# A cross attention's loop on one core: nine heads of a tile summed by GpSimd and VectorE instead of eight

## The chip, the core and the metric

The kernel runs on one core of a Trainium2 chip. The time is the device time of one execution in microseconds (us); the execution that was profiled is described by a trace of every instruction on each engine. TensorE does the matrix products, VectorE the reductions and small elementwise work, ScalarE the exponentials and copies, GpSimd (POOL in the views) elementwise work that the other two have no time for, SyncE issues the transfers.

## What is computed

A two-layer perceiver block on `x` (2 x 128 x 128, batch x latents x width) with a context of 2 x 2048 x 128. Six residual steps follow one another: an unprojected cross attention, a self attention, a quantised linear layer, a cross attention with 16 heads, a linear attention, and a mixture of experts. The change is in the fourth. What it computes:

```python
q = (queries @ Wq + bq).reshape(N, L, H, D)      # H = 16 heads of D = 8
k = (keys @ Wk + bk).reshape(N, S, H, D)         # keys = values = the context, S = 2048
v = (values @ Wv + bv).reshape(N, S, H, D)
sm = jnp.einsum('nlhd,nshd->nlhs', q, k) / math.sqrt(D)
sm = jax.nn.softmax(sm, axis=1)                  # over the 128 queries l, not over the keys
attn = jnp.einsum('nlhs,nshd->nlhd', sm, v).reshape(N, L, H * D)
return attn @ Wo + bo
```

The softmax runs over the queries. So each key position and head has a maximum and a sum of its own over 128 queries, and a tile of 128 key positions can be finished by itself: its weights are divided by the sum, which is folded into the values (`vs`), and the product is accumulated over the tiles.

## The kernel before

**Tiles and banks.** The 2 x 2048 key positions are 32 tiles of 128 (`TILES`). The key positions lie in the partitions. The 16 heads are four groups of four (`G = 4`, `GH = 4`), and the scores of one group are 4 heads x 128 queries = 512 columns, one bank of PSUM. The banks are counted by k = 4t + g for tile t and group g, and six of them go round (`SBANKS = 6`, bank k % 6). Two banks more hold the result of `apply`.

**The life of one bank k.** TensorE writes the scores (`scores(k)`, line 1302). VectorE takes the maximum of each head over its 128 columns (`maxima(k)`, line 914). TensorE subtracts it in the bank itself by a second matmul (`shift(k)`, line 1309) and signals `d_shifted_ready`. ScalarE takes the exponential out of the bank into `ex` in SBUF. After that `scores(k + 6)` may write the bank: it waits for `d_exp_ready` where k is even, and for `d_exp_sums_ready` where k is odd.

**Two kinds of exponential.** ScalarE's order is `exps(u)`, `exps_heads(u)` for u = 0 to 63, two u for each tile. `exps(u)` (line 683) handles the even bank k = 2u in one instruction of 512 columns, without sums. `exps_heads(u)` (line 692) handles the odd bank k = 2u + 1 in four instructions of 128 columns, each with ScalarE's accumulator, which leaves the head's sum in `z` (and shows as a second instruction, the read of the accumulator). So eight heads of a tile are summed by ScalarE.

**The other eight heads** are summed by GpSimd and VectorE. GpSimd adds the two halves of each head's 128 columns (`half`, line 523), scales the values of the tile before (`scale_values`, `vs`, line 516), and adds the halves again (`quart`, line 530). VectorE reduces the remaining 32 columns of each head (`sums`, line 919) and takes the reciprocal of all sixteen sums (`sums_reciprocal`, `rz`, line 932).

**The order on each engine** is written by hand, and each engine works its list in order. TensorE's list for tile t is

```python
shift(4 * t)
scores(4 * t + 3)
shift(4 * t + 1)
scores_if_any(4 * t + 4)
if t >= ALAG:
    apply(t - ALAG)
scores_if_any(4 * t + 5)
shift(4 * t + 2)
scores_if_any(4 * t + 6)
shift(4 * t + 3)
```

with `ALAG = 3`. `apply(t)` (line 1321) is eight products of the values with `ex`, sixteen matmul rows in the trace. VectorE's list for tile t is three maxima, the sums of tile t - 2, the fourth maximum, the reciprocal of tile t - 2. After the last tile TensorE runs `apply(29)`, `apply(30)`, the output projection of batch 0, and `apply(31)`.

**Ahead of the loop** the queries of each group are projected and spread into `qst` (lines 655, 903, 908, 504 and 1282), group after group.

Of the kernel before, what the change touches and what calls it, by code (L numbers as in the profile page):

```python
# [19 lines left out]
G = 4  # L20
GH = H // G
# [40 lines left out]
def perceiver(nc, a, out):  # L62
    with ExitStack() as ctx:
        def sb(name, shape, dt=F32):
            return ctx.enter_context(nc.sbuf_tensor(name, shape, dt))
# [4 lines left out]
        PS = ctx.enter_context(nc.psum_tensor("PS", [128, 8, 512], F32))  # L70
# [25 lines left out]
        wxq = sb("wxq", [D, G, G, 32])  # L96
# [27 lines left out]
        arena = sb("arena", [128, 2 * B * S])  # L124
# [4 lines left out]
        ex = arena[:, 0:ESLOTS * 8 * T].rearrange("p (n g h t) -> p n g h t", n=TSLOTS, g=G, h=GH)  # L129
# [21 lines left out]
        ehi = sb("ehi", [128, G, B * T], F32R)  # L151
        vcol_odd = sb("vcol_odd", [128, G])
        qsel = sb("qsel", [128, B, G, T], F32R)
        kst = sb("kst", [128, KPAIRS, 2 * G, 128], F32R)
        mD = sb("mD", [128, MSLOTS, GH], F32R)
        half = sb("half", [128, 2, 2, GH, T // 2])
        quart = sb("quart", [128, TSLOTS, 2, GH, T // 4])
        z = sb("z", [128, TSLOTS, G, GH])
        rz = sb("rz", [128, TSLOTS, G, GH])
        vs = sb("vs", [128, TSLOTS, G, 32])  # L160
        otmp = sb("otmp", [128, GH, T])
# [254 lines left out]
        def _(gp):  # L416
# [82 lines left out]
            layer_norm(3)  # L499
            bias_values(1)  # L500

            for g in range(G):
                gp.wait_ge(d_q_parts_ready, g + 1)
                nc.gpsimd.tensor_scalar(qst[:, 0, g, 3, :], qsel[:, 0, g, :].bitcast(F32), mask4[:, 3:4], None,
                                        ALU.mult).then_inc(d_queries_pool_ready, 1)

# [13 lines left out]

            for t in range(TILES - 1):
                gp.wait_ge(d_exp_ready, 2 * t + 2)
                nc.gpsimd.tensor_tensor(half[:, t % 2, :, :, :], ex[:, t % TSLOTS, 0:G:2, :, 0:T // 2],  # L523
                                        ex[:, t % TSLOTS, 0:G:2, :, T // 2:T], ALU.add).then_inc(d_halves_ready, 1)
                if t >= 1:
                    scale_values(t - 1)
                gp.wait_ge(d_halves_ready, t + 1)
                if t >= TSLOTS:
                    gp.wait_ge(d_sums_ready, t - TSLOTS + 1)
                nc.gpsimd.tensor_tensor(quart[:, t % TSLOTS, :, :, :], half[:, t % 2, :, :, 0:T // 4],  # L530
                                        half[:, t % 2, :, :, T // 4:T // 2], ALU.add).then_inc(d_quarters_ready, 1)
                if t in V_BIAS_TILES:
                    bias_values(4 + V_BIAS_TILES.index(t))
            scale_values(TILES - 2)
# [7 lines left out]
        def _(act):  # L542
# [45 lines left out]
            def a_probsT(b, i):  # L588
# [22 lines left out]
                                 bias=vcol[:, V_K0:V_K0 + 1]).then_inc(b_k_ready, 1)  # L611
# [38 lines left out]
            v_copy(3)  # L650
            act.wait_ge(consts_dve_ready, 3)

            def queries_high(g):
                act.wait_ge(d_q_psum_ready, g + 1)
                nc.scalar.activation(ehi[:, g, :], PS[:, g, 0:B * T], ACT.Identity, bias=vcol_odd[:, g:g + 1],
                                     scale=oddq[:, 0:1]).then_inc(d_q_high_ready, 1)

            def spread_queries(g):
                act.wait_ge(d_q_parts_ready, g + 1)
                nc.scalar.activation(qst[:, 0, g, 2, :], qsel[:, 0, g, :].bitcast(F32),  # L660
                                     ACT.Copy, scale=mask4[:, 2:3]).then_inc(d_queries_act_ready, 1)

# [13 lines left out]

            def exps(u):
                t, k = u // 2, 2 * u
                act.wait_ge(d_shifted_ready, k + 1)
                if t >= TSLOTS:  # L680
                    act.wait_ge(d_applied, t - TSLOTS + 1)
                    act.wait_ge(d_quarters_ready, t - TSLOTS + 1)
                nc.scalar.activation(ex[:, t % TSLOTS, k % G, :, :].rearrange("p h t -> p (h t)"), PS[:, k % SBANKS, :],  # L683
                                     ACT.Exp, scale=SCALE).then_inc(d_exp_ready, 1)

            def exps_heads(u):
                t, k = u // 2, 2 * u + 1
                act.wait_ge(d_shifted_ready, k + 1)
                if t >= TSLOTS:
                    act.wait_ge(d_rsums_ready, t - TSLOTS + 1)  # L690
                for h in range(GH):
                    last = nc.scalar.activation(ex[:, t % TSLOTS, k % G, h, :], PS[:, k % SBANKS, T * h:T * h + T],  # L692
                                                ACT.Exp, scale=SCALE,
                                                accum_out=z[:, t % TSLOTS, k % G, h:h + 1])
                last.then_inc(d_exp_sums_ready, 1)

            for u in range(UNITS):
# [47 lines left out]
        def _(dve):  # L745
# [152 lines left out]
            for b in range(B):  # L898
                add_next_bias(3, b, RB_XO)
            v.tensor_scalar(vcol_odd[:, :], vcol[:, V_XQ:V_XQ + G], oddq[:, 0:1], None, ALU.mult).then_inc(consts_dve_ready, 1)  # L900
            for g in range(G):
                dve.wait_ge(d_q_high_ready, g + 1)
                v.scalar_tensor_tensor(qsel[:, :, g, :], PS[:, g, 0:B * T].rearrange("p (b t) -> p b t", b=B),
                                       vcol[:, V_XQ + g:V_XQ + g + 1],
                                       ehi[:, g, :].bitcast(F32).rearrange("p (b t) -> p b t", b=B),
                                       ALU.add, ALU.subtract).then_inc(d_q_parts_ready, 1)
                dve.wait_ge(d_q_parts_ready, g + 1)
                v.tensor_tensor(qst[:, 0, g, 0:2, :], qsel[:, 0, g:g + 1, :].bitcast(F32).broadcast_to([128, 2, T]),
                                mask4[:, 0:2, None].broadcast_to([128, 2, T]), ALU.mult).then_inc(d_queries_dve_ready, 1)
            def maxima(k):  # L910
# [5 lines left out]

            def sums(t):
                dve.wait_ge(d_quarters_ready, t + 1)
                v.tensor_reduce(z[:, t % TSLOTS, 0:G:2, :], quart[:, t % TSLOTS, :, :, :], AX.X, ALU.add).then_inc(d_sums_ready, 1)  # L919

            def last_sums(t):
                for n in range(2):
                    dve.wait_ge(d_exp_ready, 2 * t + n + 1)
                    last = v.tensor_reduce(z[:, t % TSLOTS, 2 * n, :], ex[:, t % TSLOTS, 2 * n, :, :], AX.X, ALU.add)
                last.then_inc(d_sums_ready, 1)

            def sums_reciprocal(t):
# [108 lines left out]
        def _(pe):  # L1036
# [239 lines left out]
            pe.wait_ge(v_rows_ready, 2)  # L1276
            values(4)
            pe.wait_ge(xnT_ready, 6)
            for g in range(G):
                if g == 2:  # L1280
                    pe.wait_ge(x_bias_ready, 3 * B)
                mm(PS[:, g, 0:B * T], wxq[:, g, :, :].rearrange("d c r -> d (c r)"), xf, start=True, stop=True).then_inc(d_q_psum_ready, 1)
            pe.wait_ge(v_rows_ready, 4)
            values(5)
            values(6)

            def scores(k):
                t, g = k // G, k % G
                if k < G:
                    pe.wait_ge(d_queries_dve_ready, g + 1)  # L1290
                    pe.wait_ge(d_queries_act_ready, g + 1)
                    pe.wait_ge(d_queries_pool_ready, g + 1)
                    pe.wait_ge(d_q_parts_ready, g + 1)
# [221 lines left out]
```

## Time and profile before

| | us |
|---|---|
| median of 3 runs (220.55 to 220.80) | 220.74 |
| the profiled execution's own time | 220.74 |
| its span, first to last instruction | 219.0 |
| busy TensorE (matmul) / VectorE / ScalarE / GpSimd | 207.9 / 166.8 / 152.1 / 112.3 |
| maxima, 128 of 672 ns | 82.9 |
| exponentials of 512 columns, 64 of 767 ns | 49.1 |
| exponentials of one head, 256 of 460 ns | 78.2 |
| `half`, 31 of 1281 ns | 39.7 |
| `quart`, 31 of 729 ns | 22.6 |

The durations of one engine overlap: an instruction starts before the one ahead of it has been written out, so a sum of durations is more than the time that the engine needs, and the distance from start to start is what an instruction costs a full engine. "Idle before" counts only time in which nothing at all was running on the engine. TensorE's weight load (PEld) has a row of its own and runs under the matmul ahead of it; a weight load that starts late shows what TensorE waited for. The times in the trace count from the start of the span; all starts below are on that clock.

### The profile page before, as it was taken

What the parts mean: (1) busy time and instruction counts of PE and PEld (TensorE: products, weight loads), DVE (VectorE), ACT (ScalarE), POOL (GpSimd) and SP (SyncE); (2) the same over time, 40 slices, a digit from 0 to 9 for tenths busy, and PEclk for the clock granted to TensorE, in tenths of its full rate; (3) what the DMA queues carried; (4) which work ended last, traced back from release to release, by engine and by line L of the source; (5) the groups of instructions that cost most, each with busy time, mean ns of one, the idle gap of its engine ahead of it and who ended that gap; (6) DMA issues with size and microseconds to landing.
All of it is one profiled execution on the core that took longest, in us unless ns stands there. A gap on an engine that the chain in (4) does not pass through costs nothing.

```text
span 219.0 us, 5202 instructions
## 1 busy us (share of the span) xinstructions
PE 207.9 (95%) x1680; PEld 141.3 (65%) x1680; DVE 166.8 (76%) x385; ACT 152.1 (69%) x684; POOL 112.3 (51%) x168
## 2 busy tenths in 40 slices
PE   7999999999999899999999999999998899999795
PEld 6569962674886465556655566655645569678595
DVE  3385866569469989999999999999985376563583
ACT  2256167529589999999999999999991156264220
POOL 4770038101558689989898777887772250100000
PEclk9999999999999999999999999999999999999999
DMA  5945018915911344496978323330000000018600
GB/s 133 337 114 115 11 53 249 238 44 165 289 30 24 94 124 110 110 224 155 214 155 239 95 78 99 97 97 3 1 4 0 0 3 3 0 35 219 138 0 24
DMA packets 38488, 22.58 MB, mean 103 GB/s; under 512 B 4889, under 2 KB 37310, under 8 KB 38334
## 3 DMA queue, kind: packets, MB, share of 16 engines
q1 hardware_dynamic: 38318, 22.20, 39.1%
q8 instruction: 13, 0.21, 0.4%
q14 instruction: 13, 0.11, 0.2%
q10 hardware_dynamic: 144, 0.07, 0.1%
HBM read 17.63 MB, written 4.36 MB: 100 GB/s over the span
## 4 chain that ended last, share of the span: by engine, by line
PE 46%; POOL 31%; issue 10%; ACT 8%; DMA 2%; DVE 2%; POOLq 0%; SPq 0%; DVEq 0%; ACTq 0%
POOL half L523 15%; POOL quart L530 9%; POOL vs L516 5%; PE PS L1459 3%; PE PS L1450 3%; PE PS L1113 3%; PE PS L1078 3%; PE PS L1451 3%; PE PS L1045 3%; PE PS L1212 3%; ACT arena L692 2%; PE PS L1056 2%; DMA cx<-in_ctx_dram 2%; PE PS L1065 2%; PE PS L1387 2%
## 5 line engine op out<-in xcount | busy, mean ns | idle before, releaser
L914 DVE TENSOR_REDUCE mD<-PS 128x4 fp32r<-128x512 f32 x128 | 82.9, 672 | 3.9 <-PE PS L1302 2.3
L692 ACT ACTIVATE arena<-PS 128x128 f32<-128x128 f32 x256 | 78.2, 460 | 0.0
L692 ACT ACTIVATION_READ_ACCUMULATOR arena<-PS 128x1 f32 x256 | 73.8, 394 | 0.0
L1302 PE MATMUL PS<-qst,kst 128*128 128x512 f32 x128 | 55.3, 434 | 1.6 <-ACT arena L692 1.0
L683 ACT ACTIVATE arena<-PS 128x512 f32<-128x512 f32 x64 | 49.1, 767 | 0.0
L523 POOL TENSOR_TENSOR half<-arena 128x512 f32<-128x512 f32 x31 | 39.7, 1281 | 13.9 <-ACT arena L683 13.6
L1309 PE MATMUL PS<-mD,minus_r 128*128 128x512 f32 x128 | 43.6, 380 | 0.0
L1302 PEld LDWEIGHTS PS<-qst,kst 128*128 128x128 f32 x128 | 23.9, 187 | 24.0 <-issue 9.9
L1321 PE MATMUL PS<-arena,vs 128*32 128x256 f32 x512 | 34.3, 385 | 0.8 <-POOL vs L516 0.8
L433 POOL TENSOR_TENSOR rstd<-mv,mhalf 128x1 f32<-128x1 f32 x12 | 6.6, 554 | 38.8 <-DVE mv L758 38.5
L1309 PEld LDWEIGHTS PS<-mD,minus_r 128*128 128x128 f32 x128 | 24.0, 188 | 3.5 <-DVE mD L914 0.8
L1321 PEld LDWEIGHTS PS<-arena,vs 128*32 128x32 f32 x512 | 13.4, 109 | 14.7 <-issue 7.4
L530 POOL TENSOR_TENSOR quart<-half 128x256 f32<-128x256 f32 x31 | 22.6, 729 | 0.1
L732 ACT ACTIVATE arena<-PS,vcol 128x256 f32<-128x256 f32 (+1 forms) x17 | 8.0, 473 | 11.6 <-PE PS L1451 11.4
L516 POOL TENSOR_TENSOR vs<-big,rz 128x128 f32<-128x128 f32 x32 | 13.0, 407 | 4.7 <-DVE rz L932 1.8
L1009 DVE SCALAR_TENSOR_TENSOR arena<-PS,vcol,arena 128x256 f32<-128x256 f32 (+1 forms) x17 | 8.2, 484 | 8.8 <-ACT arena L732 8.7
L495 POOL TENSOR_TENSOR big<-big,rowb 128x512 f32<-128x512 f32 x8 | 10.2, 1276 | 6.8 <-ACT big L564 6.8
L919 DVE TENSOR_REDUCE z<-quart 128x8 f32<-128x256 f32 x31 | 12.7, 410 | 0.7 <-POOL quart L530 0.7
L546 ACT COPY xnT<-PS 128x128 f32<-128x128 f32 x10 | 2.3, 267 | 11.6 <-PE PS L1042 11.5
L478 POOL TENSOR_TENSOR vm<-v,onesm 128x128 f32<-128x128 f32 x16 | 6.7, 449 | 6.7 <-DVE v L866 3.4
L1450 PE MATMUL PS<-xnT,cxT 128*128 128x256 f32 x32 | 9.8, 389 | 0.0
L1459 PE MATMUL PS<-wd,arena 128*128 128x128 f32 x64 | 8.3, 278 | 1.5 <-DVE arena L1017 1.4
(212 smaller groups left out, 338.2 us busy)
## 6 DMA issues: line engine op xcount, KB each, us to landing
kst<-kscr SPq DMA_DIRECT2D x64, 128.0 KB, 2.8
kscr<-khi SPq DMA_DIRECT2D x8, 256.0 KB, 3.2
kscr<-arena SPq DMA_DIRECT2D x8, 256.0 KB, 3.5
big<-wscr SPq DMA_DIRECT2D x2, 640.0 KB, 8.6
cx<-in_ctx_dram SPq DMA_DIRECT2D x4, 256.0 KB, 4.8
cx<-in_ctx_dram SPq DMA_DIRECT2D x1, 1024.0 KB, 8.1
big<-wscr SPq DMA_DIRECT2D x2, 256.0 KB, 4.0
wxq<-in_L_xattn_Wq_dram SPq DMA_DIRECT2D x4, 64.0 KB, 4.2
```

Source lines behind the costliest of these rows:

```text
L516: nc.gpsimd.tensor_tensor(vs[:, t % TSLOTS, :, :].rearrange("p g (h d) -> p (g h) d", h=GH), vx[:, t // NT, t % NT, :].rearrange("p (h d) ...
L523: nc.gpsimd.tensor_tensor(half[:, t % 2, :, :, :], ex[:, t % TSLOTS, 0:G:2, :, 0:T // 2], ex[:, t % TSLOTS, 0:G:2, :, T // 2:T], ALU.add). ...
L530: nc.gpsimd.tensor_tensor(quart[:, t % TSLOTS, :, :, :], half[:, t % 2, :, :, 0:T // 4], half[:, t % 2, :, :, T // 4:T // 2], ALU.add).the ...
L683: nc.scalar.activation(ex[:, t % TSLOTS, k % G, :, :].rearrange("p h t -> p (h t)"), PS[:, k % SBANKS, :], ACT.Exp, scale=SCALE).then_inc( ...
L692: last = nc.scalar.activation(ex[:, t % TSLOTS, k % G, h, :], PS[:, k % SBANKS, T * h:T * h + T], ACT.Exp, scale=SCALE, accum_out=z[:, t % ...
L914: v.tensor_reduce(mD[:, k % MSLOTS, :], PS[:, k % SBANKS, :].rearrange("p (h t) -> p h t", h=GH), AX.X, ALU.max).then_inc(d_max_ready, 1)
L919: v.tensor_reduce(z[:, t % TSLOTS, 0:G:2, :], quart[:, t % TSLOTS, :, :, :], AX.X, ALU.add).then_inc(d_sums_ready, 1)
L1302: mm(PS[:, k % SBANKS, :], kst[:, t // 2 % KPAIRS, G * (t % 2) + g, :], qst[:, t // NT, g, :, :].rearrange("p h t -> p (h t)"), start=True ...
L1309: mm(PS[:, k % SBANKS, :], minus_r[:, :], mD[:, k % MSLOTS, :, None].broadcast_to([128, GH, T]), start=False, stop=True, skip_group_check= ...
L1321: last = mm(PS[32 * g:32 * g + 32, 6 + t // NT, 2 * T * part:2 * T * part + 2 * T], vs[:, t % TSLOTS, g, :], ex[:, t % TSLOTS, g, 2 * part ...
L1450: mm(PS[0:rows, n % FBANKS, 0:B * T], lg_, xf, start=True, stop=True)
L1459: last = mm(PS[:, 6 + b, 0:D], hidden[:, n, T * b:T * b + T] if n else hidden[0:I, 0, T * b:T * b + T], wd[:, n - 1, :] if n else wds[:, : ...
```

## The change

Nine heads of a tile are summed by GpSimd and VectorE, seven by ScalarE's accumulator. For that the groups are computed in the order 0, 3, 1, 2 (`GROUP`), so that heads 0 to 8 lie side by side in `ex`. Banks 4t and 4t + 1 hold groups 0 and 3 and are treated as before. Banks 4t + 2 and 4t + 3 hold groups 1 and 2: one exponential of 640 columns reads all of the first and the first head of the second, and three instructions with the accumulator follow for the other three heads. `half`, `quart`, the reduction behind them and `last_sums` take nine heads. The semaphore that each instruction raises is unchanged, and so are the orders of the lists above.

```diff
+GROUP = [0, 3, 1, 2]
+SUMMED = 9
...
-        half = sb("half", [128, 2, 2, GH, T // 2])
-        quart = sb("quart", [128, TSLOTS, 2, GH, T // 4])
+        ex_heads = arena[:, 0:ESLOTS * 8 * T].rearrange("p (n h t) -> p n h t", n=TSLOTS, h=H)
+        half = sb("half", [128, 2, SUMMED, T // 2])
+        quart = sb("quart", [128, TSLOTS, SUMMED, T // 4])
         z = sb("z", [128, TSLOTS, G, GH])
+        z_heads = z[:, :, :, :].rearrange("p n g h -> p n (g h)")
...
             for t in range(TILES - 1):
                 gp.wait_ge(d_exp_ready, 2 * t + 2)
-                nc.gpsimd.tensor_tensor(half[:, t % 2, :, :, :], ex[:, t % TSLOTS, 0:G:2, :, 0:T // 2],
-                                        ex[:, t % TSLOTS, 0:G:2, :, T // 2:T], ALU.add).then_inc(d_halves_ready, 1)
+                summed = ex_heads[:, t % TSLOTS, 0:SUMMED, :]
+                nc.gpsimd.tensor_tensor(half[:, t % 2, :, :], summed[:, :, 0:T // 2],
+                                        summed[:, :, T // 2:T], ALU.add).then_inc(d_halves_ready, 1)
...
             def exps(u):
                 t, k = u // 2, 2 * u
-                act.wait_ge(d_shifted_ready, k + 1)
+                heads = (0, GH) if u % 2 == 0 else (GH, SUMMED)
+                act.wait_ge(d_shifted_ready, k + 1 if u % 2 == 0 else k + 2)
...
-                nc.scalar.activation(ex[:, t % TSLOTS, k % G, :, :].rearrange("p h t -> p (h t)"), PS[:, k % SBANKS, :],
+                nc.scalar.activation(ex_heads[:, t % TSLOTS, heads[0]:heads[1], :].rearrange("p h t -> p (h t)"),
+                                     PS[:, k % SBANKS:k % SBANKS + 2, :].rearrange("p n c -> p (n c)")[:, 0:T * (heads[1] - heads[0])],
                                      ACT.Exp, scale=SCALE).then_inc(d_exp_ready, 1)
 
             def exps_heads(u):
                 t, k = u // 2, 2 * u + 1
+                g = GROUP[k % G]
                 act.wait_ge(d_shifted_ready, k + 1)
...
-                for h in range(GH):
-                    last = nc.scalar.activation(ex[:, t % TSLOTS, k % G, h, :], PS[:, k % SBANKS, T * h:T * h + T],
+                for h in range(u % 2, GH):
+                    last = nc.scalar.activation(ex[:, t % TSLOTS, g, h, :], PS[:, k % SBANKS, T * h:T * h + T],
                                                 ACT.Exp, scale=SCALE,
-                                                accum_out=z[:, t % TSLOTS, k % G, h:h + 1])
+                                                accum_out=z[:, t % TSLOTS, g, h:h + 1])
...
             def sums(t):
                 dve.wait_ge(d_quarters_ready, t + 1)
-                v.tensor_reduce(z[:, t % TSLOTS, 0:G:2, :], quart[:, t % TSLOTS, :, :, :], AX.X, ALU.add).then_inc(d_sums_ready, 1)
+                v.tensor_reduce(z_heads[:, t % TSLOTS, 0:SUMMED], quart[:, t % TSLOTS, :, :], AX.X, ALU.add).then_inc(d_sums_ready, 1)
...
             def scores(k):
-                t, g = k // G, k % G
+                t, i = k // G, k % G
+                g = GROUP[i]
```

The rest of the diff runs the four projections of the queries ahead of the loop in the same order of groups (bank and semaphore count by place, weights and bias by group), and makes `quart` and `last_sums` take nine heads.

## Rows read from the trace of the kernel before

**Rows 1.** The page: busy us and instructions of each engine; the chain, by engine and line.
```profile
PE 207.9 (95%) x1680; PEld 141.3 (65%) x1680; DVE 166.8 (76%) x385; ACT 152.1 (69%) x684; POOL 112.3 (51%) x168
...
POOL half L523 15%; POOL quart L530 9%; POOL vs L516 5%; PE PS L1459 3%; PE PS L1450 3%; PE PS L1113 3%; PE PS L1078 3%; PE PS L1451 3%; PE PS L1045 3%; PE PS L1212 3%; ACT arena L692 2%; PE PS L1056 2%; DMA cx<-in_ctx_dram 2%; PE PS L1065 2%; PE PS L1387 2%
```
**Rows 2.** Windows: busy us (instructions) of each engine, granted clock, DMA share, GB/s.
```profile
0.00:5.50 5.50, 3.90 (x20) 3.71 (x20) 2.16 (x9) 1.28 (x1) 2.43 (x14) 1.00 0.53 133
...
81.00:160.00 79.00, 79.00 (x626) 47.71 (x625) 75.92 (x157) 79.00 (x473) 66.43 (x83) 1.00 0.48 119
```
**Rows 3.** The page's costliest groups: busy, mean ns of one, idle before it.
```profile
L914 DVE TENSOR_REDUCE mD<-PS 128x4 fp32r<-128x512 f32 x128 | 82.9, 672 | 3.9 <-PE PS L1302 2.3
L692 ACT ACTIVATE arena<-PS 128x128 f32<-128x128 f32 x256 | 78.2, 460 | 0.0
...
L683 ACT ACTIVATE arena<-PS 128x512 f32<-128x512 f32 x64 | 49.1, 767 | 0.0
L523 POOL TENSOR_TENSOR half<-arena 128x512 f32<-128x512 f32 x31 | 39.7, 1281 | 13.9 <-ACT arena L683 13.6
...
L530 POOL TENSOR_TENSOR quart<-half 128x256 f32<-128x256 f32 x31 | 22.6, 729 | 0.1
...
L516 POOL TENSOR_TENSOR vs<-big,rz 128x128 f32<-128x128 f32 x32 | 13.0, 407 | 4.7 <-DVE rz L932 1.8
...
L919 DVE TENSOR_REDUCE z<-quart 128x8 f32<-128x256 f32 x31 | 12.7, 410 | 0.7 <-POOL quart L530 0.7
```
**Rows 4.** Timeline of tiles 17 to 19: start, duration, engine, line, count.
```profile
120.57 0.73 ACT L683 ACTIVATE arena<-PS 128x512 f32<-128x512 f32 x1
...
121.06 0.40 ACT L692 ACTIVATE arena<-PS 128x128 f32<-128x128 f32 x1
...
121.35 0.19 PEld L1302 LDWEIGHTS PS<-qst,kst 128*128 128x128 f32 x1
...
121.81 1.07 PE L1321 MATMUL PS<-arena,vs 128*32 128x256 f32 x16
...
122.06 0.76 ACT L683 ACTIVATE arena<-PS 128x512 f32<-128x512 f32 x1
...
122.81 0.50 PE L1302 MATMUL PS<-qst,kst 128*128 128x512 f32 x1
...
123.14 0.38 PE L1309 MATMUL PS<-mD,minus_r 128*128 128x512 f32 x1
...
123.56 0.78 ACT L683 ACTIVATE arena<-PS 128x512 f32<-128x512 f32 x1
123.58 0.59 PE L1309 MATMUL PS<-mD,minus_r 128*128 128x512 f32 x2
...
124.45 0.19 PEld L1302 LDWEIGHTS PS<-qst,kst 128*128 128x128 f32 x1 [0.17 <-issue]
...
126.21 0.38 PE L1309 MATMUL PS<-mD,minus_r 128*128 128x512 f32 x1
...
126.62 0.75 ACT L683 ACTIVATE arena<-PS 128x512 f32<-128x512 f32 x1
126.65 0.59 PE L1309 MATMUL PS<-mD,minus_r 128*128 128x512 f32 x2
```
**Rows 5.** Waits from 90 to 160 us: engine, line, releaser, total, times, longest.
```profile
DVE mD L914 <- PE PS L1302: 1.7, 10, 0.2
```
**Rows 6.** Groups of ScalarE ahead of the loop: busy, mean ns of one, idle.
```profile
L629 ACT ACTIVATE arena<-PS 128x512 f32<-128x512 f32 x8 | 4.1, 602 | 2.4 <-PE PS L1172 2.4
...
L585 ACT ACTIVATE arena<-PS,nmax 128x2048 f32<-128x2048 f32 x2 | 3.9, 1972 | 0.0
```
**Rows 7.** Timeline at the loop's first tile with an `apply`, and at its end.
```profile
78.07 0.73 ACT L683 ACTIVATE arena<-PS 128x512 f32<-128x512 f32 x1
...
159.98 0.78 ACT L683 ACTIVATE arena<-PS 128x512 f32<-128x512 f32 x1
...
164.59 1.07 PE L1321 MATMUL PS<-arena,vs 128*32 128x256 f32 x16 [0.84 <-POOL vs L516]
```

More of the change, by code:

```diff
@@ L500, in _ @@
             bias_values(1)
-            for g in range(G):
-                gp.wait_ge(d_q_parts_ready, g + 1)
+            for i, g in enumerate(GROUP):
+                gp.wait_ge(d_q_parts_ready, i + 1)
                 nc.gpsimd.tensor_scalar(qst[:, 0, g, 3, :], qsel[:, 0, g, :].bitcast(F32), mask4[:, 3:4], None,
@@ L529, in _ @@
                     gp.wait_ge(d_sums_ready, t - TSLOTS + 1)
-                nc.gpsimd.tensor_tensor(quart[:, t % TSLOTS, :, :, :], half[:, t % 2, :, :, 0:T // 4],
-                                        half[:, t % 2, :, :, T // 4:T // 2], ALU.add).then_inc(d_quarters_ready, 1)
+                nc.gpsimd.tensor_tensor(quart[:, t % TSLOTS, :, :], half[:, t % 2, :, 0:T // 4],
+                                        half[:, t % 2, :, T // 4:T // 2], ALU.add).then_inc(d_quarters_ready, 1)
                 if t in V_BIAS_TILES:
@@ L651, in _, with queries_high, spread_queries @@
             act.wait_ge(consts_dve_ready, 3)
-            def queries_high(g):
-                act.wait_ge(d_q_psum_ready, g + 1)
-                nc.scalar.activation(ehi[:, g, :], PS[:, g, 0:B * T], ACT.Identity, bias=vcol_odd[:, g:g + 1],
+            def queries_high(i):
+                g = GROUP[i]
+                act.wait_ge(d_q_psum_ready, i + 1)
+                nc.scalar.activation(ehi[:, g, :], PS[:, i, 0:B * T], ACT.Identity, bias=vcol_odd[:, g:g + 1],
                                      scale=oddq[:, 0:1]).then_inc(d_q_high_ready, 1)
-            def spread_queries(g):
-                act.wait_ge(d_q_parts_ready, g + 1)
+            def spread_queries(i):
+                g = GROUP[i]
+                act.wait_ge(d_q_parts_ready, i + 1)
                 nc.scalar.activation(qst[:, 0, g, 2, :], qsel[:, 0, g, :].bitcast(F32),
@@ L900, in _ @@
             v.tensor_scalar(vcol_odd[:, :], vcol[:, V_XQ:V_XQ + G], oddq[:, 0:1], None, ALU.mult).then_inc(consts_dve_ready, 1)
-            for g in range(G):
-                dve.wait_ge(d_q_high_ready, g + 1)
-                v.scalar_tensor_tensor(qsel[:, :, g, :], PS[:, g, 0:B * T].rearrange("p (b t) -> p b t", b=B),
+            for i, g in enumerate(GROUP):
+                dve.wait_ge(d_q_high_ready, i + 1)
+                v.scalar_tensor_tensor(qsel[:, :, g, :], PS[:, i, 0:B * T].rearrange("p (b t) -> p b t", b=B),
                                        vcol[:, V_XQ + g:V_XQ + g + 1],
@@ L906, in _ @@
                                        ALU.add, ALU.subtract).then_inc(d_q_parts_ready, 1)
-                dve.wait_ge(d_q_parts_ready, g + 1)
+                dve.wait_ge(d_q_parts_ready, i + 1)
                 v.tensor_tensor(qst[:, 0, g, 0:2, :], qsel[:, 0, g:g + 1, :].bitcast(F32).broadcast_to([128, 2, T]),
@@ L923, in last_sums @@
                     dve.wait_ge(d_exp_ready, 2 * t + n + 1)
-                    last = v.tensor_reduce(z[:, t % TSLOTS, 2 * n, :], ex[:, t % TSLOTS, 2 * n, :, :], AX.X, ALU.add)
+                    heads = slice(0, GH) if n == 0 else slice(GH, SUMMED)
+                    last = v.tensor_reduce(z_heads[:, t % TSLOTS, heads], ex_heads[:, t % TSLOTS, heads, :], AX.X, ALU.add)
                 last.then_inc(d_sums_ready, 1)
@@ L1278, in _ @@
             pe.wait_ge(xnT_ready, 6)
-            for g in range(G):
-                if g == 2:
+            for i, g in enumerate(GROUP):
+                if i == 2:
                     pe.wait_ge(x_bias_ready, 3 * B)
-                mm(PS[:, g, 0:B * T], wxq[:, g, :, :].rearrange("d c r -> d (c r)"), xf, start=True, stop=True).then_inc(d_q_psum_ready, 1)
+                mm(PS[:, i, 0:B * T], wxq[:, g, :, :].rearrange("d c r -> d (c r)"), xf, start=True, stop=True).then_inc(d_q_psum_ready, 1)
             pe.wait_ge(v_rows_ready, 4)
@@ L1287, in scores @@
             def scores(k):
-                t, g = k // G, k % G
+                t, i = k // G, k % G
+                g = GROUP[i]
                 if k < G:
[L1290 to L1293, printed above, removed]
+                    pe.wait_ge(d_queries_dve_ready, i + 1)
+                    pe.wait_ge(d_queries_act_ready, i + 1)
+                    pe.wait_ge(d_queries_pool_ready, i + 1)
+                    pe.wait_ge(d_q_parts_ready, i + 1)
                 if k == G:
```

## Prediction

> **What bounds the kernel now.** The page comes first [rows 1]: TensorE's matmul row is busy in 207.9 of 219.0 us, more than any other. That row is modelled and the share is a mean over stages, so the stage that changes has to be looked at by itself. In the loop's stretch from 81 to 160 us [rows 2] TensorE and ScalarE are busy without a gap (79.00 of 79), VectorE in 75.92, GpSimd in 66.43; three engines could be the bound, and busy shares can't say which. The chain of waits puts most of the loop on GpSimd's `half`, `quart` and `vs` [rows 1]. I don't follow it: a tile of GpSimd is 1281 + 729 + 407 ns = 2.42 us [rows 3], a tile takes 3.03 us (below), and `half` sat idle for 13.9 us in all before it started, nearly all for ScalarE [rows 3]. GpSimd waits for the loop, not the loop for GpSimd. VectorE waited for its scores in ten short waits of 1.7 us together in 70 us [rows 5]; it is nearly full.
>
> What decides is the timeline of three tiles [rows 4]. Take the even bank k = 70 = 4 * 17 + 2. Its exponential starts at 120.57 and lasts 0.73, to 121.30. At 121.35 TensorE's weight load for `scores(76)` starts: that bank is bank 70's, and it had to wait for this exponential. `apply(15)` follows at 121.81, `scores(77)` at 122.81, `shift(74)` at 123.14, which ends at 123.14 + 0.38 = 123.52. The exponential of bank 74 starts at 123.56, 0.04 later. So ScalarE waits for that shift, and the shift stands in TensorE's list behind a scores matmul that waits for ScalarE's exponential one tile earlier. This is a closed loop of one tile: 0.73 (exponential) + 0.05 (to the weight load) + 2.17 (121.35 to 123.52, TensorE's list) + 0.04 = 2.99, which is what the two starts are apart. The next turn, with `shift(78)` from 126.21 to 126.59: 0.78 + 0.11 + 2.14 + 0.03 = 3.06 (123.56 to 126.62). From 78.07 to 159.98 [rows 7] there are 27 tiles in 81.91 us, 3.034 each. TensorE's list is full too (its matmuls follow each other at the pace of their columns), and ScalarE's issue needs 0.49 + 1.00 in half a tile (120.57, 121.06, 122.06 in rows 4), 2.98 in a tile. The three limits lie within 0.1 us of each other. The loop of exponential, scores and shift is the one that closes in each tile.
>
> **The change, part by part.**
>
> *One head moves from the accumulator to the plain exponential.* A head with accumulator costs ScalarE 0.25 from start to start (four in 1.00 [rows 4]). The same 128 columns in a longer exponential cost, by the slope between 512 columns (602 ns) and 2048 columns (1972 ns) [rows 6], 1370 / 1536 = 0.89 ns a column, 0.11 us. The saving is 0.14 us of ScalarE in a tile, whose own need falls from 2.98 to 2.84. It is worth something only if ScalarE's issue is the bound.
>
> *The 640-column exponential needs two shifts.* It waits for `shift(4t + 3)` where the old one waited for `shift(4t + 2)`. In TensorE's list, which isn't changed, `scores(4t + 6)` stands between them. In tile 18 the second shift starts at 123.58 (the first of the two in that row) against 123.14 for the first one: it ends 0.44 later, at 123.96. Before, this second shift was just in time for the heads behind the exponential, so there is no slack to take it from. And TensorE can't have done it earlier: behind the wait for the exponential of the tile before stand `scores`, `apply`, `scores`, both shifts, all in one queue.
>
> *It also holds its banks longer.* `scores(4t + 8)` waits for the end of this exponential, which has 128 columns more.
>
> So the loop after the change is: the exponential of 640 columns, the signal, TensorE's list from the weight load of `scores(4t + 8)` to the end of the second shift, the signal. TensorE's part is 121.35 to 123.96 = 2.61 in tile 18 and 124.45 to 126.65 + 0.38 = 127.03, 2.58, in tile 19 [rows 4]. The signals are 0.05 and 0.11, and 0.04. The exponential: today's 0.73 to 0.78 are so long because ScalarE is behind with its writes; with nothing ahead of it 512 columns take 602 ns [rows 6]. In the new loop ScalarE needs 2.84 and is idle for half a microsecond before each long exponential, so I take 0.60 + 0.11 = 0.71. That gives 0.71 + 0.05 + 2.61 + 0.04 = 3.41 and 0.71 + 0.11 + 2.58 + 0.04 = 3.44, mean 3.425. For 27 tiles 92.5 us in the place of 81.91: 10.6 us more. The ends for this term: with the 128 columns free, 0.60 and 0.05, a turn is 3.30 and the term 27 * 3.30 - 81.9 = 7.2; with today's backlog kept, 0.78 + 0.11 + 0.11 + 2.61 + 0.04 = 3.65 and 16.6.
>
> *The start of the loop.* Tiles 0 to 2 have no `apply`, so TensorE's part is about 1 us shorter (121.81 to 122.81), ScalarE sets the pace, and the saving counts: 2 * 0.14 = 0.3 us earlier at tile 2. The first turn with `apply` then costs 3.43 and a backlog of some 0.1, against 3.1 before: together 0.2 later. Ends: 0 and 0.5.
>
> *The end.* TensorE's list for tile 31 has no `scores(128)`, so the turn from tile 30 to 31 is free again. Before, `apply(30)` starts at 164.59, 4.61 after the exponential at 159.98 [rows 7]. After, the way there leads through GpSimd: 0.71, `half` 1.42, `vs` 0.41, `quart` 0.80, `sums` 0.44, the reciprocal and `vs` again some 0.65, signals 0.2: 4.6. I take 0, with ends of -0.3 and +0.3.
>
> *Nine heads on GpSimd and VectorE.* GpSimd's slope is (1281 - 729) / 256 = 2.16 ns an element [rows 3]; 64 more in `half` and 32 more in `quart` are 0.14 and 0.07, so a tile is 2.63 of 3.43: hidden, with more room than before. In the loop `apply` uses `vs` three tiles later, which leaves room for the four value biases too. If that cover were gone it would be 0.2 a tile. VectorE's `sums`: (672 - 410) / 256 = 1.02 ns an element, 0.03 a tile, hidden for the same reason; uncovered it is 1 us.
>
> *The order of the groups.* The same four projections, spreads and waits, with other indices: 0. No transfer moves, and no instruction is added ahead of the loop.
>
> The sum is 10.6 + 0.2 = 10.8 us on an execution of 220.74 (span 219.0 and 1.74 around it), which is the median as well: 231.5.
>
> **Rivals.**
>
> *The saving on ScalarE is what counts, faster.* For it: ScalarE has no gap from 81 to 160 us [rows 2]. It holds if ScalarE's start at 123.56 came out of its own queue and only by chance 0.04 after the shift's end. Then a tile would fall until the next engine is full: VectorE, 75.92 / 79 of 3.03 = 2.91, so 31 * 0.12 = 3.7 us less at most; with TensorE's list of 2.99 1.2 less. I take 218.5. And the start at 123.56 is only 1.50 behind that at 122.06, 0.01 more than ScalarE's queue alone would give. Against it: the turn to 126.62 is 3.06, 0.08 more than ScalarE needs, and there again ScalarE starts 0.03 behind the end of the shift [rows 4]. The rule of the Trainium skill, Perfetto Trace Analysis, section Identifying the Most-Contended Engine, points this way: relieve the engine with the highest occupancy first, which here is ScalarE. The same page, section Optimizing Scalar/DVE Operations, says that larger operations help a saturated engine, but that where Scalar isn't saturated and causes bubbles on others "breaking up instructions may allow work to be completed sooner"; by that half the change goes the wrong way. No sum above uses either.
>
> *The backlog stays.* If the long exponential keeps lasting as today's do, 0.76 + 0.11, a turn is 3.58, and the time 220.7 + 27 * 3.58 - 81.9 + 0.2 = 235.7.
>
> *A shorter turn.* If TensorE, after waiting, closes up its list (its weights lie ready, the changes between full and quarter tiles of the array are hidden), a turn may be 3.2: 220.7 + 86.4 - 81.9 = 225.2. In turns that waited longer (0.11) TensorE's part was only 0.03 shorter, which speaks against much of this.
>
> *The clock.* TensorE would idle for half a microsecond in each turn. If its granted clock fell from 1.00 (2.4 GHz) to 0.50, its 2.6 us in a turn would double: some 70 us more. But from 0 to 5.5 us it was busy for only 3.90 of 5.50 at a granted 1.00 [rows 2].
>
> **How the numbers follow.** The forecast has 0.81, faster 0.05, the backlog 0.09, the shorter turn 0.04, the clock 0.01. From no change one can tell about 0.2%, 0.44 us. Inside the forecast a turn of 3.34 to 3.55 gives 229.2 to 234.9; I take 229.0 to 235.0, which leaves out the rivals and the tails of the forecast. Slower: 0.95; of the faster case 0.01 falls within 0.2%, so faster 0.04 and same 0.01.
>
> **What would show it.** Right: in the loop the 640-column exponentials start 3.4 us apart, each 0.04 behind the end of `shift(4t + 3)`; ScalarE is idle about 0.5 us before each, with TensorE's L1309 as releaser; the weight load of `scores(4t + 8)` starts 0.05 to 0.11 after the exponential's end; the exponential lasts near 0.71; GpSimd idles more before `half` than today; the clock is 1.00. Wrong: ScalarE still without gaps, tiles of 3.0 us or less, or a turn in which VectorE's maxima or GpSimd's `vs` end last.

## The result and the profile after

The changed kernel takes 231.15 us (median of four runs, 231.04 to 231.22) where the kernel before takes 220.74: a ratio of 1.0477, 95% interval [1.0463, 1.0491]. The forecast was 231.5, in a range of 229.0 to 235.0. The profiled execution took 231.15 as well, with a span of 229.4, so 10.4 us more from the first to the last instruction. Of all the executions behind the times in this document, one, of the last experiment's kernel, took 694.40 us where its five others took 219.09 to 220.02; it is left out, and what held it is not known.

From the page of the changed kernel: busy time of the engines, the clock by slices, and the groups that answer to [rows 1] and [rows 3].

```profile
PE 214.0 (93%) x1680; PEld 141.4 (62%) x1680; DVE 167.9 (73%) x385; ACT 150.3 (66%) x620; POOL 117.6 (51%) x168
...
PEclk9999999999999999999999999999999999999999
...
L924 DVE TENSOR_REDUCE mD<-PS 128x4 fp32r<-128x512 f32 x128 | 82.6, 671 | 13.0 <-PE PS L1314 13.0
...
L702 ACT ACTIVATE arena<-PS 128x128 f32<-128x128 f32 x224 | 60.2, 310 | 0.0
L528 POOL TENSOR_TENSOR half<-arena 128x576 f32<-128x576 f32 x31 | 44.0, 1418 | 21.8 <-ACT arena L691 21.8
...
L691 ACT ACTIVATE arena<-PS 128x512 f32<-128x512 f32 x64 | 42.8, 668 | 11.7 <-PE PS L1321 11.7
...
L535 POOL TENSOR_TENSOR quart<-half 128x288 f32<-128x288 f32 x31 | 24.7, 796 | 0.1
...
L929 DVE TENSOR_REDUCE z<-quart 128x9 f32<-128x288 f32 x31 | 13.8, 445 | 1.1 <-POOL quart L535 1.1
```

TensorE has the same 1680 matmuls and no less clock; its busy time has grown by 6.1 us with the same work: the row is modelled, and it counts the whole 0.38 us of a matmul behind which the next one starts late, against 0.22 where they follow each other. ScalarE has 32 heads with accumulator fewer. What is new stands behind the bars: the maxima are preceded by 13.0 us of idle time where it was 3.9 [rows 3], `half` by 21.8 where it was 13.9, and the plain exponentials, which had no idle time at all ahead of them, by 11.7 us, ended by L1321, the shift. `half` grew to 1418 ns and `quart` to 796, as nine heads against eight would have it.

The stretch from 81 to 160 us (busy us of TensorE, weight loads, VectorE, ScalarE, GpSimd; clock), against [rows 2]:

```profile
81.00:160.00 79.00, 74.96 (x556) 42.69 (x555) 68.31 (x139) 69.07 (x370) 63.65 (x74) 1.00 0.49 118
```

ScalarE was busy in all 79.00 us and is now busy in 69.07. All four engines have room and none is the bound, which points to a closed chain. The waits from 90 to 160 us name its links (engine and line, what it waited for, total, times, longest), against [rows 5]:

```profile
POOL half L528 <- ACT arena L691: 14.8, 18, 0.9
...
DVE mD L924 <- PE PS L1314: 9.8, 21, 0.5
ACT arena L691 <- PE PS L1321: 8.4, 20, 0.5
...
PEld PS L1314 <- ACT arena L691: 4.8, 10, 0.5
```

The timeline of one tile (start, duration, engine, line), against [rows 4]:

```profile
122.53 0.70 ACT L691 ACTIVATE arena<-PS 128x640 f32<-128x640 f32 x1 [0.38 <-PE PS L1321]
...
123.35 0.19 PEld L1314 LDWEIGHTS PS<-qst,kst 128*128 128x128 f32 x1 [0.55 <-issue]
...
123.38 0.47 PE L1314 MATMUL PS<-qst,kst 128*128 128x512 f32 x1 [0.22 <-ACT arena L691]
...
123.78 1.07 PE L1333 MATMUL PS<-arena,vs 128*32 128x256 f32 x16
...
124.79 0.50 PE L1314 MATMUL PS<-qst,kst 128*128 128x512 f32 x1
...
125.12 0.38 PE L1321 MATMUL PS<-mD,minus_r 128*128 128x512 f32 x1
...
125.33 0.39 PE L1314 MATMUL PS<-qst,kst 128*128 128x512 f32 x1
...
125.56 0.59 PE L1321 MATMUL PS<-mD,minus_r 128*128 128x512 f32 x2
...
125.98 0.70 ACT L691 ACTIVATE arena<-PS 128x640 f32<-128x640 f32 x1 [0.45 <-PE PS L1321]
...
126.74 0.19 PEld L1314 LDWEIGHTS PS<-qst,kst 128*128 128x128 f32 x1 [0.49 <-ACT arena L691]
```

The 640-column exponential starts at 122.53 and ends at 123.23. The weight load of `scores(4t + 8)` starts at 123.35 (the view puts its wait down to "issue", but that of the matmul behind it, at 123.38, to this exponential), `apply` at 123.78, `scores(4t + 9)` at 124.79, `shift(4t + 6)` at 125.12, `scores(4t + 10)` at 125.33, `shift(4t + 7)` at 125.56; it ends at 125.94, and the next 640-column exponential starts at 125.98, after 0.45 us in which ScalarE had nothing to do. That is the turn: 0.70 + 0.12 + 2.59 + 0.04 = 3.45. In the next one the weight load comes 0.06 behind the exponential (126.68 to 126.74), and the turn is 3.38.

The two ends of the loop, against [rows 7]:

```profile
78.21 0.70 ACT L691 ACTIVATE arena<-PS 128x640 f32<-128x640 f32 x1 [0.46 <-PE PS L1321]
...
170.32 0.70 ACT L691 ACTIVATE arena<-PS 128x640 f32<-128x640 f32 x1 [0.38 <-PE PS L1321]
...
174.96 1.07 PE L1333 MATMUL PS<-arena,vs 128*32 128x256 f32 x16 [0.95 <-POOL vs L520]
```

From 78.21 to 170.32 are 27 turns of 3.412, 92.11 us, where 81.91 stood. `apply(30)` starts 4.64 behind the exponential (4.61 before). 10.20 in the turns, 0.14 ahead of them, 0.03 behind: 10.4, the whole difference of the spans. The 0.14 is itself a difference: tiles 0 to 2 and the first turn with `apply` took 0.26 longer (9.26 against 9.00), and the loop began 0.12 earlier.

### The profile page after: what moved, and what is told of

It is laid out like the page before. It is cut to its first block, busy times and chain, and to the rows that moved or that the text cites. A ratio compares the mean times of both kernels' runs of the same rounds, so it can differ in the third digit from the quotient of the medians.

```text
span 229.4 us, 5138 instructions
## 1 busy us (share of the span) xinstructions
PE 214.0 (93%) x1680; PEld 141.4 (62%) x1680; DVE 167.9 (73%) x385; ACT 150.3 (66%) x620; POOL 117.6 (51%) x168
## 4 chain that ended last, share of the span: by engine, by line
PE 44%; POOL 29%; issue 15%; ACT 7%; DMA 2%; DVE 1%; POOLq 0%; SPq 0%; DVEq 0%; ACTq 0%
POOL half L528 12%; POOL quart L535 9%; POOL vs L520 5%; PE PS L1462 3%; PE PS L1471 3%; PE PS L1124 3%; PE PS L1089 3%; PE PS L1463 3%; PE PS L1056 3%; PE PS L1223 2%; PE PS L1067 2%; ACT arena L702 2%; PE PS L1076 2%; DMA cx<-in_ctx_dram 2%; PE PS L1084 2%
## 5 line engine op out<-in xcount | busy, mean ns | idle before, releaser
L1314 PE MATMUL PS<-qst,kst 128*128 128x512 f32 x128 | 56.8, 446 | 5.7 <-ACT arena L691 2.9
L702 ACT ACTIVATE arena<-PS 128x128 f32<-128x128 f32 x224 | 60.2, 310 | 0.0
L528 POOL TENSOR_TENSOR half<-arena 128x576 f32<-128x576 f32 x31 | 44.0, 1418 | 21.8 <-ACT arena L691 21.8
L702 ACT ACTIVATION_READ_ACCUMULATOR arena<-PS 128x1 f32 x224 | 53.3, 244 | 0.0
L691 ACT ACTIVATE arena<-PS 128x512 f32<-128x512 f32 x64 | 42.8, 668 | 11.7 <-PE PS L1321 11.7
L1321 PE MATMUL PS<-mD,minus_r 128*128 128x512 f32 x128 | 43.6, 380 | 0.0
L1321 PEld LDWEIGHTS PS<-mD,minus_r 128*128 128x128 f32 x128 | 24.0, 188 | 5.5 <-issue 0.4
L535 POOL TENSOR_TENSOR quart<-half 128x288 f32<-128x288 f32 x31 | 24.7, 796 | 0.1
L929 DVE TENSOR_REDUCE z<-quart 128x9 f32<-128x288 f32 x31 | 13.8, 445 | 1.1 <-POOL quart L535 1.1
```

The lines of the kernel that those rows point to most:

```text
L528: nc.gpsimd.tensor_tensor(half[:, t % 2, :, :], summed[:, :, 0:T // 2], summed[:, :, T // 2:T], ALU.add).then_inc(d_halves_ready, 1)
L535: nc.gpsimd.tensor_tensor(quart[:, t % TSLOTS, :, :], half[:, t % 2, :, 0:T // 4], half[:, t % 2, :, T // 4:T // 2], ALU.add).then_inc(d_q ...
L691: nc.scalar.activation(ex_heads[:, t % TSLOTS, heads[0]:heads[1], :].rearrange("p h t -> p (h t)"), PS[:, k % SBANKS:k % SBANKS + 2, :].re ...
L702: last = nc.scalar.activation(ex[:, t % TSLOTS, g, h, :], PS[:, k % SBANKS, T * h:T * h + T], ACT.Exp, scale=SCALE, accum_out=z[:, t % TSL ...
L929: v.tensor_reduce(z_heads[:, t % TSLOTS, 0:SUMMED], quart[:, t % TSLOTS, :, :], AX.X, ALU.add).then_inc(d_sums_ready, 1)
L1321: mm(PS[:, k % SBANKS, :], minus_r[:, :], mD[:, k % MSLOTS, :, None].broadcast_to([128, GH, T]), start=False, stop=True, skip_group_check= ...
```

## Experiments

All times below are medians; the kernel before was run beside them, at 220.81 us for the first four and 220.85 us for the last three. "Turn" is the mean distance between the exponentials of banks 4t + 2 from tile 3 to tile 30 in the trace.

**The wait alone.** The kernel before, eight heads and 512 columns, but ScalarE waits for both shifts:

```diff
 def exps(u):
     t, k = u // 2, 2 * u
-    act.wait_ge(d_shifted_ready, k + 1)
+    act.wait_ge(d_shifted_ready, k + 1 if u % 2 == 0 else k + 2)
```

> The kernel before with one edit: the plain exponential of bank 4t + 2 (512 columns, eight heads summed outside ScalarE as before) waits for both shifts of the pair. Theory (the closed turn of exponential, scores, apply, scores, two shifts): a turn of 0.60 + 0.08 + 2.60 + 0.04 = 3.32 us in the place of 3.034, 27 turns, +7.7 us: about 228.4, and ScalarE idle before that exponential in each tile. Rival (the loss comes from nine heads on GpSimd and VectorE, or from the longer exponential itself): no change, 220.7.

228.24 us, ratio 1.0334 [1.0316, 1.0351]; turn 3.307. One tile of it, from the pair of shifts to `apply`:

```profile
124.37 0.59 PE L1309 MATMUL PS<-mD,minus_r 128*128 128x512 f32 x2
...
124.79 0.60 ACT L683 ACTIVATE arena<-PS 128x512 f32<-128x512 f32 x1 [0.19 <-PE PS L1309]
...
125.44 0.19 PEld L1302 LDWEIGHTS PS<-qst,kst 128*128 128x128 f32 x1 [0.38 <-ACT arena L683]
...
125.87 1.07 PE L1321 MATMUL PS<-arena,vs 128*32 128x256 f32 x16
```

The first of the two shifts ends at 124.37 + 0.38 = 124.75 and the exponential starts at 124.79; TensorE's weight load waits until its end at 125.39 and `apply` follows. Waiting for the second shift costs 7.4 us by itself: most of the loss, with no head moved and no instruction longer. The changed kernel's turn is 0.105 longer than this one, and its exponential 0.70 - 0.60 = 0.10: the 128 columns go straight into the turn, 27 * 0.105 = 2.8 us. The two parts, 7.4 and 2.8, make 10.2 of the 10.4.

**Nine heads without the wait and without the longer exponential.** The changed kernel, with the ninth head in an instruction of its own:

```diff
             def exps(u):
                 t, k = u // 2, 2 * u
-                heads = (0, GH) if u % 2 == 0 else (GH, SUMMED)
-                act.wait_ge(d_shifted_ready, k + 1 if u % 2 == 0 else k + 2)
+                h = GH * (u % 2)
+                act.wait_ge(d_shifted_ready, k + 1)
...
-                nc.scalar.activation(ex_heads[:, t % TSLOTS, heads[0]:heads[1], :].rearrange("p h t -> p (h t)"),
-                                     PS[:, k % SBANKS:k % SBANKS + 2, :].rearrange("p n c -> p (n c)")[:, 0:T * (heads[1] - heads[0])],
+                nc.scalar.activation(ex_heads[:, t % TSLOTS, h:h + GH, :].rearrange("p h t -> p (h t)"), PS[:, k % SBANKS, :],
                                      ACT.Exp, scale=SCALE).then_inc(d_exp_ready, 1)
...
+                if u % 2:
+                    nc.scalar.activation(ex[:, t % TSLOTS, g, 0, :], PS[:, k % SBANKS, 0:T],
+                                         ACT.Exp, scale=SCALE).then_inc(d_ninth_ready, 1)
                 for h in range(u % 2, GH):
```

The new instruction stands in `exps_heads`, and GpSimd's `half` (and the last tile's sums) wait for `d_ninth_ready` too.

> Nine heads summed by GpSimd and VectorE as in the changed kernel, but the exponential stays at 512 columns and waits for one shift, and the ninth head is an exponential of 128 columns of its own without accumulator. Theory: the turn is as before, since neither the shift waited for nor the bank's holding time changes, and the longer sums are hidden: 220.7, within 1 us (ScalarE then needs 0.49 + 1.00 + 0.49 + 0.16 + 0.75 = 2.89 in a tile, TensorE's own list 2.98, so up to 1.5 us may be gained). Rival (nine heads cost on GpSimd or VectorE): near 231. Rival (ScalarE's need is what sets the pace before): 31 * 0.09, about 218.

220.07 us, ratio 0.9966 [0.9953, 0.9979]; turn 3.003. The nine heads on GpSimd and VectorE cost nothing here, and the idea of the change, to spare ScalarE an accumulator, gains 0.3% once it does not come with a wait. One tile:

```profile
120.44 0.60 ACT L693 ACTIVATE arena<-PS 128x512 f32<-128x512 f32 x1
...
121.14 0.38 PE L1327 MATMUL PS<-mD,minus_r 128*128 128x512 f32 x1
...
121.36 0.40 PE L1320 MATMUL PS<-qst,kst 128*128 128x512 f32 x1
...
121.68 1.07 PE L1339 MATMUL PS<-arena,vs 128*32 128x256 f32 x16
...
122.69 0.50 PE L1320 MATMUL PS<-qst,kst 128*128 128x512 f32 x1
...
123.02 0.38 PE L1327 MATMUL PS<-mD,minus_r 128*128 128x512 f32 x1
...
123.43 0.60 ACT L693 ACTIVATE arena<-PS 128x512 f32<-128x512 f32 x1
```

`apply`, `scores`, `shift` follow as in the kernel before, and the exponentials are 2.99 apart. But the shift ends at 123.02 + 0.38 = 123.40 and the exponential still starts 0.03 later. So the turn looks closed here too, yet the exponential lasts only 0.60; by the prediction's sum of a turn (exponential, signal, 2.17, signal) this would be 2.86. What is left is TensorE's own list. The scores matmul that needs this exponential's bank starts at 121.36, 0.22 behind the shift ahead of it, and `apply` 0.32 behind that: in this tile ScalarE doesn't hold it. Of the waits from 90 to 160 us that the view names, none of TensorE is for ScalarE any more, though 17.4 us of its weight loads' waits stand under "issue", without a releaser.

**One matmul out of the turn.** The changed kernel with

```diff
             shift(4 * t + 2)
-            scores_if_any(4 * t + 6)
             shift(4 * t + 3)
+            scores_if_any(4 * t + 6)
```

> The changed kernel with the second shift of the pair ahead of scores(4t + 6) in TensorE's list. Theory: one matmul of 0.22 us leaves the closed turn, 3.41 becomes 3.19, 27 * 0.22 = 5.9 us less: 225.2. Rival (the turn closes over VectorE or GpSimd, or ScalarE's longer exponential is itself the cost): no change, 231.2.

224.60 us, ratio 1.0176 [1.0160, 1.0191]; turn 3.181.

```profile
124.62 0.50 PE L1314 MATMUL PS<-qst,kst 128*128 128x512 f32 x1
...
124.96 0.59 PE L1321 MATMUL PS<-mD,minus_r 128*128 128x512 f32 x2
...
125.39 0.40 PE L1314 MATMUL PS<-qst,kst 128*128 128x512 f32 x1
...
125.59 0.70 ACT L691 ACTIVATE arena<-PS 128x640 f32<-128x640 f32 x1 [0.16 <-PE PS L1321]
```

The two shifts follow each other from 124.96, and the exponential starts at 125.59, 0.04 behind the end of the second. The turn lost 0.231 and the kernel 6.5 us (5.9 were expected: one matmul of 0.22). The order of TensorE's list carries the loss.

**The turn opened.** The changed kernel with all four shifts ahead of `apply` (and `scores(3)` ahead of the loop):

```diff
 shift(4 * t)
-scores(4 * t + 3)
+scores_if_any(4 * t + 4)
 shift(4 * t + 1)
-scores_if_any(4 * t + 4)
+shift(4 * t + 2)
+scores_if_any(4 * t + 5)
+shift(4 * t + 3)
+scores_if_any(4 * t + 6)
 if t >= ALAG:
     apply(t - ALAG)
-scores_if_any(4 * t + 5)
-shift(4 * t + 2)
-scores_if_any(4 * t + 6)
-shift(4 * t + 3)
+scores_if_any(4 * t + 7)
```

> The changed kernel with TensorE's list in another order: all four shifts of a tile and the first three scores matmuls of the next come ahead of apply, the fourth behind it. Theory: the turn from exponential to exponential is then 0.70 + 0.08 + 0.10 + 4 * 0.22 + 0.38 + 0.04 = 2.2 us and no longer closes; what is left is each engine's own list (TensorE 2.98, ScalarE 2.84, VectorE 2.93): 219.5 to 221.5, so the whole loss comes back. Rival (the loss is in the 640-column exponential, or in nine heads): stays above 229.

220.07 us, ratio 0.9969 [0.9956, 0.9981]; turn 3.029. The whole loss is gone, with the 640-column exponential, the two shifts and the nine heads all in place. Its waits from 90 to 160 us:

```profile
PEld PS L1333 <- POOL vs L520: 6.9, 20, 0.4
POOL half L528 <- ACT arena L691: 6.9, 18, 0.4
...
ACT arena L691 <- PE PS L1321: 0.5, 3, 0.2
```

ScalarE waits for the shift 0.5 us in all where it was 8.4. The first line reads as if `apply` waited for GpSimd's `vs`, but it did not. It is idle time of the row of weight loads, put down to whatever ended near its end. `apply(18)` starts at 131.80, 0.32 behind the scores matmul at 131.49, and in each tile of this stretch it is 0.32 or 0.33; the `vs` that it needs was done at 128.69. What is left of the turn is TensorE's list, 2.98 to 3.01 in most tiles, and a few long turns (below).

**What set the pace of the kernel before.** Only TensorE's list is changed in the kernel before, to the same open order.

> The kernel before, eight heads and all, with TensorE's list in the order in which the closed turn is open (all four shifts and three of the next tile's scores ahead of apply). What set the 3.034 us of a tile in the kernel before? Theory A: ScalarE's write-out. Its heads end 0.258 apart though they start 0.250 apart, so it needs 8 * 0.258 + 2 * 0.485 = 3.03 in a tile, and opening the turn changes nothing: 220.8, ScalarE without a gap, its exponentials lasting 0.8 and more. Theory B (as the prediction had it): the turn exponential, scores, apply, scores, shift. Opened, a tile falls to TensorE's 2.98, 31 * 0.05 = 1.6 us less, 219.2.

220.89 us, ratio 0.9995 [0.9982, 1.0008]; turn 3.044. Opening the turn brings nothing while ScalarE has eight heads with accumulator. The plain exponentials of this kernel and of the one with the ninth head apart (duration ns min/median/max):

```profile
L683 ACT ACTIVATE arena<-PS x64: 597/815/886, 67.6 to 163.2; 128x512 f32<-128x512 f32 x64
```

```profile
L693 ACT ACTIVATE arena<-PS x64: 597/625/856, 67.9 to 162.1; 128x512 f32<-128x512 f32 x64
```

815 ns against 625: ScalarE is behind with its writes in the first and not in the second. TensorE's waits in the reordered kernel (L692 are the heads):

```profile
PEld PS L1302 <- ACT arena L692: 10.8, 33, 0.4
```

The view names waits of TensorE for ScalarE's heads, whose banks it needs, and none of ScalarE. The 10.8 us are idle time of the weight loads, most of it under a running matmul; what TensorE loses is about 0.06 us in a tile, the 3.044 of this turn against the 2.984 of its list when nothing holds it (below). That ScalarE sets the pace shows in the first tiles of the kernel before as well:

```profile
69.07 0.63 ACT L683 ACTIVATE arena<-PS 128x512 f32<-128x512 f32 x1
...
70.54 0.68 ACT L683 ACTIVATE arena<-PS 128x512 f32<-128x512 f32 x1
...
72.02 0.71 ACT L683 ACTIVATE arena<-PS 128x512 f32<-128x512 f32 x1
...
73.50 0.76 ACT L683 ACTIVATE arena<-PS 128x512 f32<-128x512 f32 x1
```

The starts are 1.47 or 1.48 apart, but the ends (69.70, 71.22, 72.73, 74.26) 1.51 to 1.53. ScalarE may start early, but it finishes half a tile in 1.52 us: 3.04 a tile, which is the 3.034 measured.

**The value biases in halves.** GpSimd adds a bias to the values in tiles 3, 6, 9 and 12, 1.28 us each time. In both kernels that beat the old one the turns from tiles 6, 9, 12 and 15, three tiles later, were long: 3.09 to 3.13 with the ninth head apart, 3.16 to 3.32 with the open turn, and 2.98 to 3.01 in most others. Each bias is cut into two of half the size in successive tiles (`bias_half` is `bias_values` on half the rows, and the second half raises the semaphore):

```diff
-                if t in V_BIAS_TILES:
-                    bias_values(4 + V_BIAS_TILES.index(t))
+                for n in range(2):
+                    if t - n in V_BIAS_TILES:
+                        bias_half(4 + V_BIAS_TILES.index(t - n), n)
```

> The kernel with the ninth head's exponential apart, and GpSimd's four value biases in the loop (1.28 us each) in two halves over two tiles. In the run without this, the turns with a bias behind them were 3.09 to 3.13 and all others 2.98 to 2.99. Theory: GpSimd's tile of 2.63 + 1.28 = 3.9 us is late for the exponentials' and apply's waits there; halves make 3.27, and half of the excess or all of it goes: 0.3 to 0.5 us less, 219.6 to 219.8. Rival (the long turns have another cause, such as the keys' transfers, which lie in the same stretch): no change, 220.1.

219.06 us, ratio 0.9924 [0.9902, 0.9947]; turn 2.984, and from tile 4 to 30 every one is 2.98 or 2.99. In the trace the 27 turns take 80.58 us against 81.09 without the halves: 0.5 us, as expected. So the biases caused the long turns; by which wait is not shown. The measured 1.0 us is more than that. The rest lies ahead of the loop, where this edit does nothing, and the start of the loop differs from profile to profile: the loop's first exponential starts at 67.23 in one profile and at 67.87 in the other, and between 67.23 and 68.21 over these seven: before, after, the ninth head apart, the open turn, before reordered, and the two with halves. The stretch from 81 to 159 us:

```profile
81.00:159.00 78.00, 78.00 (x627) 47.68 (x625) 77.14 (x158) 78.00 (x446) 71.35 (x87) 1.00 0.50 120
```

The same halves in the 640-column kernel with the open turn:

> The 640-column kernel with the open order of TensorE's list, and the value biases in halves over two tiles. In the run without this, five turns near the biases were 3.06 to 3.32 where the rest were 2.99 to 3.01: 0.9 us in all. Theory: most of it goes, 219.2 to 219.6. Rival (the keys' transfers or the four spreads of the queries in the same stretch): no change, 220.1.

219.52 us (five executions), ratio 0.9939 [0.9916, 0.9962]; turn 3.000, the 27 turns 81.00 us against 81.77. Again the long turns behind the biases go. The median is 0.55 lower than without the halves, but the two intervals overlap, so that the times alone do not show the gain. The two profiled executions took 219.91 us without and 220.02 with the halves: the 0.77 saved in the turns is hidden there by a loop that began 0.85 later.

## Why the prediction was right, and where it was not

| step | forecast | measured |
|---|---|---|
| a turn, tiles 3 to 30 | 3.425 | 3.412 |
| 27 turns against before | +10.6 | +10.2 |
| 640-column exponential | 0.71 | 0.70 |
| exponential's end to the weight load | 0.05 to 0.11 | 0.06 to 0.12 |
| weight load to the second shift's end | 2.58 to 2.61 | 2.59 |
| ahead of tile 3's exponential | +0.2 | +0.14 |
| loop's end | 0 | +0.03 |
| time | 231.5 | 231.15 |

**The turn, right and tested.** The wait alone gives 7.4 us, the 128 columns 2.8; taking one matmul out of the turn gives back 6.5, opening it gives back all. The 0.4 that the sum was too high is the turn's 0.013, times 27. The 128 columns were priced at 0.11 and took 0.10: the slope in [rows 6] is from two instructions of which the longer one also reads `nmax`.

**The start of the loop, part luck.** The forecast had tiles 0 to 2 0.28 earlier and a first turn with `apply` of 3.43 and a backlog of 0.1; they were 0.20 earlier, and the turn was 3.56 against 3.10. That makes 0.26. The total of 0.14, so near the 0.2, also has the loop's start 0.12 earlier, which no term of the sum is for.

**Hidden work, right.** The longer sums cost nothing, neither in the changed kernel nor with the ninth head apart. GpSimd's slope of 2.16 ns an element gave 1.42 and 0.80 for `half` and `quart`, measured 1418 and 796 ns; VectorE's `sums` grew by 35 ns (0.03 forecast). The value biases are hidden in a turn of 3.41, but no longer in one of 2.99: cover that is there at one pace need not be there at the next.

**Wrong: what bounds the kernel before.** The prediction said that the turn of exponential, scores and shift "is the one that closes in each tile", and gave ScalarE's need as 2.98. The need was taken from starts. The ends of the exponentials are 1.52 apart, so it is 3.04, and ScalarE was the bound: reordering TensorE's list left the time at 220.89, while one accumulator less made it 220.07. The 0.73 to 0.78 of the old exponentials in [rows 4] were the sign, against 602 ns in [rows 6] for the same columns. That stretch is backlog.

And the first turn that the prediction added up, from 120.57 to 123.56, was not closed by the exponential. It read a wait from the late weight load at 121.35; the matmuls show none:

```profile
121.27 0.38 PE L1309 MATMUL PS<-mD,minus_r 128*128 128x512 f32 x1
...
121.49 0.39 PE L1302 MATMUL PS<-qst,kst 128*128 128x512 f32 x1
...
124.25 0.38 PE L1309 MATMUL PS<-mD,minus_r 128*128 128x512 f32 x1
...
124.48 0.47 PE L1302 MATMUL PS<-qst,kst 128*128 128x512 f32 x1
...
124.87 1.07 PE L1321 MATMUL PS<-arena,vs 128*32 128x256 f32 x16
```

`scores(76)` at 121.49 starts 0.22 behind the shift, and `apply` at 121.81 [rows 4] 0.32 behind that, as wherever nothing holds TensorE. In the next tile the steps are 0.23 and 0.39: there it did wait for the exponential. Every second tile is like this, with turns of 3.06 to 3.10 between turns of 2.98 to 3.00, and the mean is ScalarE's 3.03 to 3.04. The sums of 2.99 and 3.06 fitted both and did not tell them apart. The forecast did not suffer: the 81.91 us of before were measured, and the new turn was added up from an exponential without backlog.

**The first rival.** Its mechanism was right, but not for this kernel: the saving on ScalarE does count once the wait is gone, down to TensorE's list of 2.98 as the next bound. The prediction worked out 1.2 us less for that bound and chose 218.5; 0.7 was measured at first, and 1.8 in the measured time with the biases in halves, part of which is the earlier start of the loop. The rule of the Trainium skill, Perfetto Trace Analysis, section Identifying the Most-Contended Engine, names the engine whose relief gained those 0.7 us (ScalarE, busy in 79.00 of 79; TensorE's weight loads in 47.71), and the kernel that relieved it by a merged instruction was 10.4 us slower. The same page of the Trainium skill, section Optimizing Scalar/DVE Operations, says that grouping can help a saturated engine, and that breaking up may help where the engine is not saturated and makes others wait. The changed kernel is in the second case (ScalarE 69.07 of 79, TensorE waiting for its exponential), and there the pair of 231.15 (one instruction of 640) and 220.07 (512 and 128) agrees: with the list unchanged, the same columns in two instructions are 11 us faster.

The rivals of a kept backlog, a shorter turn and a falling clock did not come: 703 ns in the median of the long exponentials, 2.59 in TensorE's part, and a clock of 1.00 with TensorE's matmul row busy in 94.9% of the stretch.

**Open:** that TensorE's own list is the bound of 2.98 in the kernel of 219.06 is argued from its trace, not shown by a run; a shorter list wasn't tried. The trace speaks for it: from tile 4 to 30 the scores matmul ahead of `apply` always starts 0.22 behind its shift and `apply` 0.32 or 0.33 behind the scores, while in the kernel before these steps were up to 0.25 and 0.40 in every second tile.

## What to carry to other kernels

Before two instructions are merged, look at what the merged one has to wait for and what waits for its end: merging the columns saved ScalarE 0.14 us in a tile and put 0.44 of waiting and 0.1 of holding into a chain that closes once a tile. Where a wait closes a chain over an engine's hand-written list, the order of that list is the cure: moving the tile's last two shifts, with the scores between them, ahead of `apply` brought 231.15 to 220.07. Take a wait of TensorE from the starts of its matmuls, and not from its weight loads alone, which can start late without delaying anything. To find an engine's true need, compare its ends and not only its starts; an instruction that lasts longer in the loop than the same shape elsewhere is standing in a backlog.

## What the runs showed of the hardware

ScalarE starts heads with accumulator 0.25 us apart while it ends them 0.258 apart, so durations grow from one instruction to the next: the same 512 columns took 602 ns at the start of the loop, 797 ns five exponentials later and 840 ns at most. In the kernels where ScalarE has room, the median is 597 to 627 ns. One exponential that reads 640 columns over two banks lasts 703 ns against 597 to 616 ns for 512 columns: 128 columns cost about 0.1 us and the step into the second bank nothing that shows.
